# The exponent's shift of an attention: a row of the score product, or the exponential's bias

## The chip, the cores and the metric

The kernel runs on one core of a Trainium2 chip. The metric is the device time of one execution in microseconds (us). Before the change three runs took 1814.53, 1815.71 and 1815.79 us; their median is 1815.71 us. Durations in this text come from one further execution that the hardware profiler recorded.

## The reference

The input is one image of 256 channels by 64 x 64 positions, that is 4096 tokens of 256 channels. Three things happen to it:

- An attention with 8 heads of 32 channels. Each token is normalised over its channels and projected to q, k and v; q and k are divided by their own lengths; then `attn = softmax(q . k * temperature)` over 4096 keys, and the output is `attn . v`, followed by a projection and a residual addition.
- A layer norm and a gate that chooses 2 of 8 experts for each token.
- The experts, two matrix products with a Gelu between them, weighted and added.

The temperature is one number for each head (all ones in the data given). Since q and k have length one, no score exceeds the head's temperature in size, and the softmax can be computed with a fixed shift in place of the row's maximum: `exp(score + shift)` with `shift = 64 - max(|temperature|, 64)`, which is zero up to a temperature of 64. The sum in the denominator gets the same shift, so that the quotient is the softmax.

## The kernel before, in words

Every engine has its own program, ordered by hand; semaphores join them. There are three phases, and no instruction of one overlaps the next except where written so.

1. `qkv_phase` (to about 141 us): eight blocks of 512 tokens are normalised and projected. q and k are split into a high and a low part, so that three products of the fast 32-bit matmul make one accurate product. The parts go to DRAM (`qk_parts`), and those of head 0 also straight into the SBUF tiles `q_rows` and `k_rows`. v stays in SBUF. The SP engine issues all loads and stores, in program order.
2. `back_phase`, which begins with the attention (141 to about 1254 us) and ends with projection, layer norm, gate and the sorting of tokens to experts.
3. `expert_phase` (from about 1357 us): 37 tiles of 256 token slots go through the experts' products.

In the attention, `k_rows` and `q_rows` hold for each of two heads (the one at work and the next) 128 rows of 4096 tokens. Rows 0 to 95 are the three products of parts: k high, k high, k low against q high, q low, q high. Row 96 of `q_rows` is the shift of the head, rows 97 to 127 are zero, and rows 96 to 127 of `k_rows` are one. So the 128-row product gives the score with the shift already added.

The work of a head is cut into two blocks of 2048 queries (16 blocks in all), and each block into 32 steps of 128 keys. A step has two units of 1024 queries:

- PE multiplies a unit's scores (`scores`, L571, two matmuls of 512 columns) into one of three PSUM buffers (`NS = 3`). It may write a buffer when the exponential of the unit three before it is done (`pe.wait_ge(exp_done, unit - NS + 1)`).
- ACT takes the exponential of a unit from PSUM into `probs` in SBUF (L663), which has six slots of a step each (`NP = 6`).
- PE multiplies a step's `probs` with v (`products`, L583, four column tiles at once, in 32 bits).
- DVE adds the `probs` of the steps in groups of 11, 11 and 10 (L698), and PE sums each group over the keys (`denominators`, L603).
- Once in a block the outputs are copied (ACT L651, L655), turned (PE L611, L618) and divided (DVE L675, L680).

PE's order is written out. Three steps make a round of six units:

```
scores(unit); scores(unit + 1); scores(unit + 2)
products(step - 1)
scores(unit + 3); scores(unit + 4); scores(unit + 5)
products(step); products(step + 1)
```

Ten rounds and two more steps make a block. The denominators and the two turns stand behind fixed steps, at the end of `products`.

The shift is computed on DVE in `qkv_phase` for 8 heads on 8 partitions (L394 to L400) and spread over 512 columns (`shift_rows`). SP then waits for it and for two memsets of GpSimd (L212, L214, which fill rows 96 to 127), and issues sixteen small DMAs: eight into the DRAM tensor `shift`, eight into row 96 for head 0. `attention` loads a head's q and k rows with six DMAs, of which the sixth (L553) brings the row of the shift (`LOADS = 6 * DMA`).

Of the kernel before, what the change touches and what calls it, by code (L numbers as in the profile page):

```python
# [6 lines left out]
F32 = mybir.dt.float32  # L7
# [14 lines left out]
P = 128  # L22
# [28 lines left out]
    return sb, ps, sem  # L51


def qkv_phase(nc, x, w_qkv_t, temperature, qk_dram, shift_dram, v_sb, k_rows, q_rows):

# [17 lines left out]
    with ExitStack() as ctx:  # L75
# [3 lines left out]
        mean_ones = sb("mean_ones", [P, P], F32)  # L79
        eps_c = sb("eps_c", [P, 1], F32)  # L80
        temp_row = sb("temp_row", [P, NH], F32)
        temp_col = sb("temp_col", [HEADS, 1], F32)
        temp_neg = sb("temp_neg", [HEADS, 1], F32)
        temp_abs = sb("temp_abs", [HEADS, 1], F32)
        shift_col = sb("shift_col", [HEADS, 1], F32)
        shift_zero = sb("shift_zero", [HEADS, TB], F32)
        shift_rows = sb("shift_rows", [HEADS, TB], F32R)
        x_blk = sb("x_blk", [P, 2, CC, TB], F32)
        x_cen = sb("x_cen", [P, CC, TB], F32)
        x_parts = sb("x_parts", [P, 2, 2, CC, TB], F32R)  # L90
# [20 lines left out]
        temp_loaded = sem("temp_loaded")  # L111
        consts_set = sem("consts_set")
        ident_set = sem("ident0_set")
        rows_set = sem("rows_set")
        shift_step = sem("shift_step")
        shift_stored = sem("shift_stored")
        shift_loaded = sem("shift_loaded")
        mean_ready = sem("mean_ready")
        w_high_ready = sem("w_high_ready")
        w_low_ready = sem("w_low_ready")  # L120
# [39 lines left out]
        @block.sync  # L160
        def _(sp):
            for buffer_stored in stored:
                sp.sem_inc(buffer_stored, START)
            sp.dma_start(x_blk[:, 0], x_blocks[:, :, 0:TB]).then_inc(x_loaded[0], DMA)
            sp.dma_start(w_qkv[:], w_view).then_inc(w_loaded, DMA)
            sp.dma_start(x_blk[:, 1], x_blocks[:, :, TB:2 * TB]).then_inc(x_loaded[1], DMA)
            sp.dma_start(temp_col[:], temperature).then_inc(temp_loaded, DMA)
            sp.dma_start(temp_row[:, 0:HEADS], temperature.rearrange("h a -> a h").to_broadcast([P, HEADS])
                         ).then_inc(temp_loaded, DMA)
            sp.wait_ge(shift_step, 4)  # L170
            sp.wait_ge(rows_set, 2)
            for n in range(NB):
                sp.dma_start(shift_dram[:, n * TB:(n + 1) * TB].bitcast(F32), shift_rows[:].bitcast(F32)
                             ).then_inc(shift_stored, DMA)
                sp.dma_start(q_rows[3 * D:3 * D + 1, 0, n * TB:(n + 1) * TB].bitcast(F32),
                             shift_rows[0:1].bitcast(F32)).then_inc(shift_loaded, DMA)

            def store(i, u):
                tokens = bass.ds((2 * i + u) * TB, TB)
                for kind, rows in enumerate((q_rows, k_rows)):  # L180

                    sp.wait_ge(low_ready, START + 2 * Q * (2 * i + u) + 2 * (Q - 1) + kind + 1)
                    for c in range(CC):
                        dst = qk_dram[kind, :, c * P:(c + 1) * P, tokens]
                        sp.dma_start(dst.rearrange("s p t -> p s t").bitcast(F32),
                                     parts[:, u, kind, c].bitcast(F32)).then_inc(stored[u], DMA)
                    for r, part in enumerate(ROW_PARTS[kind]):
                        sp.dma_start(rows[r * D:(r + 1) * D, 0, tokens].bitcast(F32),
                                     parts[0:D, u, kind, 0, part].bitcast(F32)).then_inc(stored[u], DMA)

            with sp.Fori(0, NB // 2 - 1) as i:
                for u in range(2):
                    sp.wait_ge(cen_ready, 2 * i + u + 1)
                    sp.dma_start(x_blk[:, u], x_blocks[:, :, bass.ds((2 * i + u + 2) * TB, TB)]
                                 ).then_inc(x_loaded[u], DMA)
                    store(i, u)
            for u in range(2):
                store(NB // 2 - 1, u)
            for buffer_stored in stored:
                sp.wait_ge(buffer_stored, START + DMA * STORES * NB // 2)  # L200
            sp.wait_ge(shift_stored, DMA * NB)
            sp.wait_ge(shift_loaded, DMA * NB)

        @block.gpsimd
        def _(pool):
            nc.gpsimd.memset(ident[:], 0.0).then_inc(ident_set, 1)
            pool.wait_ge(ident_set, 1)
            nc.gpsimd.affine_select(out=ident[:], in_=ident[:], compare_op=ALU.not_equal, fill=1.0, base=0,
                                    pattern=[[-1, P]], channel_multiplier=1).then_inc(ident_set, 1)

            pool.wait_ge(ident_set, 2)
            nc.gpsimd.memset(q_rows[3 * D:, :].bitcast(F32), 0.0).then_inc(rows_set, 1)  # L212
            pool.wait_ge(rows_set, 1)
            nc.gpsimd.memset(k_rows[3 * D:, :].bitcast(F32), 1.0).then_inc(rows_set, 1)  # L214

        @block.tensor
        def _(pe):
# [149 lines left out]
        def _(dve):  # L367
# [2 lines left out]
            nc.vector.memset(mean_ones[:], 1.0 / C).then_inc(consts_set, 1)  # L370
            nc.vector.memset(eps_c[:], LN_C_EPS).then_inc(consts_set, 1)
            nc.vector.memset(temp_row[:, HEADS:], 1.0)
            nc.vector.memset(shift_zero[:], 0.0)

            def center(i, u):

# [5 lines left out]
            def x_low(i, u):  # L382
# [7 lines left out]
                                    ).then_inc(w_low_ready, 1)  # L390
            x_low(0, 0)

            dve.wait_ge(temp_loaded, DMA * 2)
            nc.vector.tensor_scalar(temp_neg[:], temp_col[:], -1.0, None, ALU.mult).then_inc(shift_step, 1)  # L394
            dve.wait_ge(shift_step, 1)
            nc.vector.tensor_tensor(temp_abs[:], temp_col[:], temp_neg[:], ALU.max).then_inc(shift_step, 1)
            dve.wait_ge(shift_step, 2)
            nc.vector.tensor_scalar(shift_col[:], temp_abs[:], EXP_SAFE, -1.0, ALU.max, ALU.mult).then_inc(shift_step, 1)
            dve.wait_ge(shift_step, 3)
            nc.vector.tensor_scalar(shift_rows[:], shift_zero[:], shift_col[:], EXP_SAFE, ALU.add, ALU.add  # L400
                                    ).then_inc(shift_step, 1)

            def low(n, u, q):
                for kind in range(2):
# [84 lines left out]
TS = TB // P  # L489


def attention(nc, sem, psum, ident, ones, qk_dram, shift_dram, v_sb, k_rows, q_rows, probs, group_sum, out_raw,
              den_raw, rden, out_all, marks):
    STEPS = SB * KT
    HALVES = 2
# [42 lines left out]
    out_ready = sem("out_ready")  # L538
    consts_set, ident_set = marks
    head_loaded = [even_loaded, odd_loaded]  # L540
    LOADS = 6 * DMA

    def sync(sp):
        def load(h):
            u = h % 2
            for rows, part in ((0, 0), (D, 0), (2 * D, 1)):
# [3 lines left out]
                         qk_dram[0, :, h * D:(h + 1) * D, :].bitcast(F32)).then_inc(head_loaded[u], DMA)  # L550
            sp.dma_start(q_rows[2 * D:3 * D, u].bitcast(F32),
                         qk_dram[0, 0, h * D:(h + 1) * D, :].bitcast(F32)).then_inc(head_loaded[u], DMA)
            sp.dma_start(q_rows[3 * D:3 * D + 1, u].bitcast(F32),  # L553
                         shift_dram[h:h + 1, :].bitcast(F32)).then_inc(head_loaded[u], DMA)

        load(1)
        for h in range(2, HEADS):
# [3 lines left out]
    def tensor(pe):  # L561
        def scores(unit):
# [6 lines left out]
            for j in range(HQ // TB):  # L569
                q0 = (s * QB + half * (HQ // TB) + j) * TB  # L570
                mm = nc.tensor.matmul(ps_s[:, unit % NS, j * TB:(j + 1) * TB],  # L571
                                      k_rows[:, h % 2, kt * P:(kt + 1) * P], q_rows[:, h % 2, q0:q0 + TB],
                                      start=True, stop=True)
            mm.then_inc(s_ready, 1)

# [70 lines left out]
    def scalar(act):  # L646
# [10 lines left out]
        for unit in range(UNITS * NSB):  # L657
            m, half = unit // HALVES, unit % HALVES
            if half == 0 and m >= NP:
# [1 line left out]
                act.wait_ge(add_done, adds_with(m - NP))  # L661
            act.wait_ge(s_ready, unit + 1)
            nc.scalar.activation(probs[:, m % NP, half * HQ:(half + 1) * HQ], ps_s[:, unit % NS],  # L663
                                 ACT.Exp).then_inc(exp_done, 1)
            if unit >= UNITS and unit % UNITS == COPY_OUT_AFTER:
                copy_output(unit // UNITS - 1)
            if unit >= UNITS and unit % UNITS == COPY_DEN_AFTER:
# [73 lines left out]
    return Late(w_proj, w_gate, b_gate, dump_zero, b1_all, b2_all, w1_first, x_blk, w2_first, w1_raw, w2_raw)  # L741


def back_phase(nc, x_rows, w_proj_t, Wg, bg, W1, b1, W2, b2, qk_dram, shift_dram, tok_dram, out_dram, v_sb, k_rows,
               q_rows, late, ident, gather_idx, scatter_idx, slot_sel, tile_bounds):

    HIGH, LOW = 0, 1
# [11 lines left out]
    with ExitStack() as ctx:  # L759
# [8 lines left out]
        with ExitStack() as attention_only:  # L768
# [102 lines left out]
        tab_ready = sem("tab_ready")  # L871

        attn_sync, attn_tensor, attn_scalar, attn_vector, scores_done, products_done, o_copied, out_ready = attention(
            nc, sem, psum, ident, ones, qk_dram, shift_dram, v_sb, k_rows, q_rows, probs, group_sum, out_raw, den_raw,
            rden, out_all, (consts_set, ident_set))
        block = ctx.enter_context(nc.Block())

# [664 lines left out]
def program(nc, x, x_rows, w_qkv_t, w_proj_t, temperature, Wg, bg, W1, b1, W2, b2, out):  # L1542
    I32 = mybir.dt.int32
    U32 = mybir.dt.uint32
    qk_dram = nc.dram_tensor("qk_parts", [2, 2, C, HW], F32R, kind="Internal").ap()
    shift_dram = nc.dram_tensor("shift", [HEADS, HW], F32R, kind="Internal").ap()
    tok_dram = nc.dram_tensor("tok", [HW, ROW], F32, kind="Internal").ap()
    with ExitStack() as ctx:
        sb, _, _ = allocators(nc, ctx)
        ident = sb("ident", [P, P], F32)  # L1550
        gather_idx = sb("gather_idx", [P, N_COLS], U32)
        scatter_idx = sb("scatter_idx", [P, N_COLS], U32)
        slot_sel = sb("slot_sel", [P, N_COLS, TOP_K], F32)
        tile_bounds = sb("tile_bounds", [P, E + 1], I32)
        with ExitStack() as early:
# [1 line left out]
            k_rows = sb_early("k_rows", [P, 2, HW], F32R)  # L1557
            q_rows = sb_early("q_rows", [P, 2, HW], F32R)
            v_sb = sb_early("v_tokens", [P, KT, C], F32)
            qkv_phase(nc, x, w_qkv_t, temperature, qk_dram, shift_dram, v_sb, k_rows, q_rows)  # L1560
        late = late_tensors(sb)
        back_phase(nc, x_rows, w_proj_t, Wg, bg, W1, b1, W2, b2, qk_dram, shift_dram, tok_dram, out, v_sb, k_rows,
                   q_rows, late, ident, gather_idx, scatter_idx, slot_sel, tile_bounds)
        expert_phase(nc, W1, W2, tok_dram, out, ident, gather_idx, scatter_idx, slot_sel, tile_bounds, late)

# [37 lines left out]
```

## Time and profile before

| What | Value |
|---|---|
| median of three runs | 1815.71 us |
| the profiled execution | 1817.66 us |
| its span, first to last instruction | 1815.8 us |
| PE busy | 1744.0 us, 96% |
| DVE busy | 1464.8 us, 81% |
| ACT busy | 1346.9 us, 74% |
| POOL busy | 238.2 us, 13% |
| granted TensorE clock, mean | 0.977 of full speed |

Busy time is counted where an engine has at least one instruction under way; matmuls overlap each other, so PE counts as busy also where it gives less than its peak. A wait is put down to the instruction that ended it. "PEld" is the weight load of a matmul, which runs beside the matmul before it. A group's "mean" is the duration of one instruction from its start to its end; consecutive instructions of ACT overlap a little, so that the distance from start to start (called the pitch below) is shorter than the duration.

### The profile page before, as it was taken

To read this page: it belongs to the slowest core of one execution; us is meant where nothing else is said; L and a number is where in the kernel's file an instruction comes from. 1 tells how busy PE (TensorE), PEld (TensorE's weight loads), DVE (VectorE), ACT (ScalarE), POOL (GpSimd) and SP (SyncE) were. 2 spreads that over 40 slices of the span, in tenths; PEclk is the share of its full clock that TensorE was granted. 3 is DMA by queue.
4 is the path that set the end of the run, shared out by engine and by line. 5 is a ranking of instruction groups with operands and counts; after the bars stand their busy time and mean duration, and the time that the engine had idled before them with its cause. 6 is when DMAs were issued, how large, how long until landed. Compare 5 with 4: busy or idle time off the path is not lost. (4 is left out here: it accounts for less than half of the span.)

```text
span 1815.8 us, 30457 instructions
## 1 busy us (share of the span) xinstructions
PE 1744.0 (96%) x11420; PEld 1076.0 (59%) x11421; DVE 1464.8 (81%) x1315; ACT 1346.9 (74%) x1812; POOL 238.2 (13%) x242
## 2 busy tenths in 40 slices
PE   7978999999999999999999999999859999999997
PEld 5863444444444444444444444445759999999997
DVE  5877999999999999999999999999765555455543
ACT  4547889888888888888888898895246665655543
POOL 3000000000000000000000000000004454445544
PEclk9998999999999999999999999999859999999998
DMA  2663002002002002002002002003414433344223
GB/s 98 215 212 96 4 1 64 7 1 63 8 1 62 10 1 60 11 1 59 12 1 58 13 1 83 1 1 117 162 46 98 91 68 82 70 93 93 44 44 42
DMA packets 59742, 99.56 MB, mean 55 GB/s; under 512 B 11061, under 2 KB 41525, under 8 KB 58165
## 3 DMA queue, kind: packets, MB, share of 16 engines
q1 hardware_dynamic: 45244, 78.21, 14.8%
q0 software_dynamic: 14400, 20.01, 6.7%
q8 instruction: 65, 1.06, 0.3%
q14 instruction: 33, 0.27, 0.1%
HBM read 59.75 MB, written 35.29 MB: 52 GB/s over the span
## 5 line engine op out<-in xcount | busy, mean ns | idle before, releaser
L663 ACT ACTIVATE probs<-psum 128x1024 f32<-128x1024 f32 x1024 | 967.7, 1036 | 129.7 <-PE psum L571 123.9
L698 DVE TENSOR_TENSOR group_sum<-group_sum,probs 128x2048 f32<-128x2048 f32 x416 | 953.4, 2292 | 41.9 <-ACT probs L663 1.4
L571 PE MATMUL psum<-q_rows,k_rows 128*128 128x512 f32 x2048 | 594.8, 418 | 11.0 <-POOL ident L923 11.0
L571 PEld LDWEIGHTS psum<-q_rows,k_rows 128*128 128x128 f32 x2048 | 350.8, 188 | 372.4 <-ACT probs L663 302.6
L583 PE MATMUL psum<-probs,v_tokens 128*32 128x512 f32 x4096 | 513.0, 601 | 0.0
L1463 ACT ACTIVATE h_raw<-ps_h,b_cur 128x256 f32<-128x256 f32 x296 | 122.3, 464 | 159.5 <-PE ps_h L1414 157.3
L583 PEld LDWEIGHTS psum<-probs,v_tokens 128*32 128x32 f32 x4096 | 98.7, 108 | 223.0 <-issue 169.4
L1513 DVE TENSOR_TENSOR h_parts<-h_raw,h_parts 128x512 fp32r<-128x512 f32 x148 | 102.3, 692 | 133.6 <-ACT h_parts L1468 133.5
L926 POOL MEMSET dump_zero<- 128x512 f32 x1 | 0.5, 530 | 970.4 <-PE psum L571 970.4
L1368 POOL DMA_INDIRECT out<-y,s_cols x74 | 119.7, 1618 | 61.7 <-DVE y L1528 35.6
L1414 PE MATMUL ps_h<-xt_parts,w_first 128*128 128x256 f32 x960 | 120.7, 285 | 1.9 <-DVE xt_parts L1500 1.5
L1414 PEld LDWEIGHTS ps_h<-xt_parts,w_first 128*128 128x128 f32 x960 | 118.4, 191 | 2.7 <-issue 2.7
L1426 PE MATMUL ps_y<-w_first,h_parts 128*128 128x256 f32 x960 | 118.2, 282 | 0.0
L1426 PEld LDWEIGHTS ps_y<-w_first,h_parts 128*128 128x128 f32 x960 | 114.5, 188 | 0.0
L698 DVE TENSOR_TENSOR group_sum<-probs 128x2048 f32<-128x2048 f32 x48 | 109.6, 2283 | 5.6 <-ACT probs L663 5.6
L1414 PE MATMUL ps_h<-xt_parts,w_parts 128*128 128x256 f32 x816 | 100.7, 282 | 0.0
L1426 PE MATMUL ps_y<-w_parts,h_parts 128*128 128x256 f32 x816 | 100.7, 282 | 0.0
L1468 ACT ACTIVATE h_parts<-h_raw 128x512 fp32r<-128x512 f32 x148 | 93.6, 632 | 7.6
L1414 PEld LDWEIGHTS ps_h<-xt_parts,w_parts 128*128 128x128 f32 x816 | 99.1, 188 | 0.0
L1426 PEld LDWEIGHTS ps_y<-w_parts,h_parts 128*128 128x128 f32 x816 | 97.5, 188 | 0.0
L1524 DVE TENSOR_TENSOR y_bias<-ps_y,b_all 128x512 f32<-128x512 f32 x37 | 25.5, 690 | 82.4 <-PE ps_y L1426 82.4
L1346 POOL DMA_INDIRECT x_slots<-tok,g_cols x74 | 75.8, 1024 | 42.3 <-POOL g_cols L1354 30.7
(172 smaller groups left out, 1036.6 us busy)
## 6 DMA issues: line engine op xcount, KB each, us to landing
qk_parts<-parts SPq DMA_DIRECT2D x32, 512.0 KB, 3.4
w_raw<-W SPq DMA_DIRECT2D x16, 1024.0 KB, 5.6
k_rows<-qk_parts SPq DMA_DIRECT2D x21, 512.0 KB
q_rows<-qk_parts SPq DMA_DIRECT2D x7, 1024.0 KB
x_blk<-x SPq DMA_DIRECT2D x8, 512.0 KB, 3.7
x_blk<-x_rows SPq DMA_DIRECT2D x8, 512.0 KB, 5.5
out<-x_res SPq DMA_DIRECT2D x8, 512.0 KB, 3.2
tok<-x_tok SPq DMA_DIRECT2D x8, 512.0 KB, 3.4
```

Source lines behind the costliest of these rows:

```text
L571: mm = nc.tensor.matmul(ps_s[:, unit % NS, j * TB:(j + 1) * TB], k_rows[:, h % 2, kt * P:(kt + 1) * P], q_rows[:, h % 2, q0:q0 + TB], star ...
L583: mm = nc.tensor.matmul(ps_o[j * D:(j + 1) * D, :], v_sb[:, kt, h * D:(h + 1) * D], probs[:, m % NP, j * TB:(j + 1) * TB], start=kt == 0, ...
L663: nc.scalar.activation(probs[:, m % NP, half * HQ:(half + 1) * HQ], ps_s[:, unit % NS], ACT.Exp).then_inc(exp_done, 1)
L698: nc.vector.tensor_tensor(group_sum[:, (NG * n + g) % 2], first, probs[:, m % NP], ALU.add).then_inc(add_done, 1)
L1346: nc.gpsimd.indirect_dma_start(out=x_slots[:, c], out_offset=None, in_=tok_dram[:, :], in_offset=bass.IndirectOffsetOnAxis(ap=columns[:, c ...
L1368: nc.gpsimd.indirect_dma_start(out=acc_dram[:, :], out_offset=bass.IndirectOffsetOnAxis(ap=s_cols[:, c:c + 1], axis=0), in_=y[:, c], in_of ...
L1414: mm = nc.tensor.matmul(ps_h[:, jb, k], w1[u][:, a, c, j * P:(j + 1) * P], xt[:, b, c], start=n == 0, stop=n == CC * len(TERMS) - 1)
L1426: mm = nc.tensor.matmul(ps_y[:, s], h[:, a, j, s * P:(s + 1) * P], w2[u][:, b, j], start=j == 0 and n == 0 and s == 0, stop=j == HJ - 1 an ...
L1463: last = nc.scalar.activation(h_raw[:, jb % 2, k], ps_h[:, jb, k], ACT.Gelu, bias=b1_cur[:, u, j:j + 1])
L1468: nc.scalar.activation(h[:, HIGH, jb * PAIR:(jb + 1) * PAIR], h_raw[:, jb % 2], ACT.Copy).then_inc(h_high, 1)
L1513: nc.vector.tensor_tensor(h[:, LOW, jb * PAIR:(jb + 1) * PAIR], h_raw[:, jb % 2], h[:, HIGH, jb * PAIR:(jb + 1) * PAIR].bitcast(F32), ALU. ...
L1524: nc.vector.tensor_tensor(y_bias[:], ps_y[:], b2_all[:, bass.ds(e, 1)].to_broadcast([P, CH, C]), ALU.add).then_inc(bias_added, 1)
```

## The change

The shift is no longer a row of the product. It is computed on all 128 partitions as a tile of 8 columns, one for each head, and given to the exponential as its bias, one number for each partition. The score product contracts 96 rows in place of 128. What goes: the two memsets of GpSimd, the sixteen small DMAs with SP's two waits ahead of them, a load of the temperature, a memset and the tiles for the shift, the DRAM tensor, and the sixth load of a head. The new tile takes 32 bytes of every partition, and the tiles behind it move by as much.

```diff
@@ qkv_phase
             sp.dma_start(x_blk[:, 1], x_blocks[:, :, TB:2 * TB]).then_inc(x_loaded[1], DMA)
-            sp.dma_start(temp_col[:], temperature).then_inc(temp_loaded, DMA)
             sp.dma_start(temp_row[:, 0:HEADS], temperature.rearrange("h a -> a h").to_broadcast([P, HEADS])
                          ).then_inc(temp_loaded, DMA)
-            sp.wait_ge(shift_step, 4)
-            sp.wait_ge(rows_set, 2)
-            for n in range(NB):
-                sp.dma_start(shift_dram[:, n * TB:(n + 1) * TB].bitcast(F32), shift_rows[:].bitcast(F32)
-                             ).then_inc(shift_stored, DMA)
-                sp.dma_start(q_rows[3 * D:3 * D + 1, 0, n * TB:(n + 1) * TB].bitcast(F32),
-                             shift_rows[0:1].bitcast(F32)).then_inc(shift_loaded, DMA)
...
-            pool.wait_ge(ident_set, 2)
-            nc.gpsimd.memset(q_rows[3 * D:, :].bitcast(F32), 0.0).then_inc(rows_set, 1)
-            pool.wait_ge(rows_set, 1)
-            nc.gpsimd.memset(k_rows[3 * D:, :].bitcast(F32), 1.0).then_inc(rows_set, 1)
...
-            nc.vector.tensor_scalar(shift_col[:], temp_abs[:], EXP_SAFE, -1.0, ALU.max, ALU.mult).then_inc(shift_step, 1)
+            nc.vector.tensor_scalar(temp_low[:], temp_abs[:], EXP_SAFE, -1.0, ALU.max, ALU.mult).then_inc(shift_step, 1)
             dve.wait_ge(shift_step, 3)
-            nc.vector.tensor_scalar(shift_rows[:], shift_zero[:], shift_col[:], EXP_SAFE, ALU.add, ALU.add
-                                    ).then_inc(shift_step, 1)
+            nc.vector.tensor_scalar(shift[:], temp_low[:], EXP_SAFE, None, ALU.add)
@@ attention
-    LOADS = 6 * DMA
+    LOADS = 5 * DMA
+    SCORE_ROWS = 3 * D
...
-            sp.dma_start(q_rows[3 * D:3 * D + 1, u].bitcast(F32),
-                         shift_dram[h:h + 1, :].bitcast(F32)).then_inc(head_loaded[u], DMA)
...
-                                      k_rows[:, h % 2, kt * P:(kt + 1) * P], q_rows[:, h % 2, q0:q0 + TB],
+                                      k_rows[0:SCORE_ROWS, h % 2, kt * P:(kt + 1) * P],
+                                      q_rows[0:SCORE_ROWS, h % 2, q0:q0 + TB],
...
             nc.scalar.activation(probs[:, m % NP, half * HQ:(half + 1) * HQ], ps_s[:, unit % NS],
-                                 ACT.Exp).then_inc(exp_done, 1)
+                                 ACT.Exp, bias=shift[:, m // STEPS:m // STEPS + 1]).then_inc(exp_done, 1)
```

SP's program at the start of `qkv_phase` before the change, where the sixteen small DMAs (L173 and L175 in turn, three pairs of the eight shown) stand between the first loads and the loop over the blocks:

```order
3 L166 DMA x_blk<-x 128x2x512
4 L167 DMA temp_col<-temperature 8x1
5 L168 DMA temp_row<-temperature 128x8
6 L173 DMA shift<-shift_rows 8x512
7 L175 DMA q_rows<-shift_rows 1x16x32
8 L173 DMA shift<-shift_rows 8x512
9 L175 DMA q_rows<-shift_rows 1x16x32
10 L173 DMA shift<-shift_rows 8x512
11 L175 DMA q_rows<-shift_rows 1x16x32
```

The same place of SP's program after the change (line numbers are those of the changed kernel):

```order
3 L160 DMA x_blk<-x 128x2x512
4 L161 DMA temp_row<-temperature 128x8
5 L177 UNCONDITIONAL_BRANCH
6 L177 ISA
7 L180 ISA
8 L180 DMA x_blk<-x 128x2x512
```

The load of the third block of x, the first instruction of the loop, now follows the load of the temperature with only the loop's entry between them.

ACT's program at the start of the attention, before the change (`psum` holds the scores, `out_raw` is the copy of the outputs, `den_raw` that of the denominators):

```order
96 L663 ACT_TABLE_LOAD
97 L663 ACTIVATE probs<-psum 128x1024 x67
98 L651 ACTIVATE out_raw<-psum 128x512
99 L663 ACTIVATE probs<-psum 128x1024 x9
100 L655 ACTIVATE den_raw<-psum 128x512
```

And after it:

```order
96 L641 ACT_TABLE_LOAD
97 L641 ACTIVATE probs<-psum,shift 128x1024 x67
98 L629 ACTIVATE out_raw<-psum 128x512
99 L641 ACTIVATE probs<-psum,shift 128x1024 x9
100 L633 ACTIVATE den_raw<-psum 128x512
```

ACT's order is unchanged; each of the 1024 exponentials now reads `shift` as a second operand.

## Rows read from the trace of the kernel before

**Rows 1.** Windows: the attention; busy us and instructions of each engine, clock, DMA.
```profile
141.00:1254.00 1113.00, 1111.98 (x6642) 473.76 (x6643) 1065.24 (x495) 981.90 (x1056) 1.03 (x3) 1.00 0.10 24
```

**Rows 2.** Lines by form: costliest groups; busy us, mean ns, idle before, releaser.
```profile
L663 ACT ACTIVATE probs<-psum 128x1024 f32<-128x1024 f32 x1024 | 967.7, 1036 | 129.7 <-PE psum L571 123.9 <-DVE group_sum L698 4.8
L571 PEld LDWEIGHTS psum<-q_rows,k_rows 128*128 128x128 f32 x2048 | 350.8, 188 | 372.4 <-ACT probs L663 302.6 <-DVE ones L1054 11.3 <-issue 6.7
```

**Rows 3.** Timeline of ACT, one block: start, us, engine, line, operands, count, idle before.
```profile
561.42 0.61 ACT L651 ACTIVATE out_raw<-psum 128x512 f32<-128x512 f32 x1
...
571.86 5.74 ACT L663 ACTIVATE probs<-psum 128x1024 f32<-128x1024 f32 x6 [0.18 <-PE psum L571]
...
597.88 5.61 ACT L663 ACTIVATE probs<-psum 128x1024 f32<-128x1024 f32 x6 [0.67 <-PE psum L571]
604.15 5.61 ACT L663 ACTIVATE probs<-psum 128x1024 f32<-128x1024 f32 x6 [0.67 <-PE psum L571]
...
630.81 0.62 ACT L651 ACTIVATE out_raw<-psum 128x512 f32<-128x512 f32 x1
```

**Rows 4.** Timeline of PE in the same block: a round without and one with a stall.
```profile
574.00 1.64 PE L571 MATMUL psum<-q_rows,k_rows 128*128 128x512 f32 x6
...
597.02 1.67 PE L571 MATMUL psum<-q_rows,k_rows 128*128 128x512 f32 x6
...
599.62 1.91 PE L571 MATMUL psum<-q_rows,k_rows 128*128 128x512 f32 x6
601.45 1.92 PE L583 MATMUL psum<-probs,v_tokens 128*32 128x512 f32 x16
603.30 1.66 PE L571 MATMUL psum<-q_rows,k_rows 128*128 128x512 f32 x6
```

**Rows 5.** Timeline of the weight loads: scores waiting for an exponential, first and last, and one.
```profile
152.38 0.30 PEld L571 LDWEIGHTS psum<-q_rows,k_rows 128*128 128x128 f32 x2 [0.32 <-ACT probs L663]
...
600.78 0.30 PEld L571 LDWEIGHTS psum<-q_rows,k_rows 128*128 128x128 f32 x2 [0.41 <-ACT probs L663]
...
1245.08 0.30 PEld L571 LDWEIGHTS psum<-q_rows,k_rows 128*128 128x128 f32 x2 [0.42 <-ACT probs L663]
```

**Rows 6.** Timeline of DVE in the same block: nine additions, and the next.
```profile
590.16 21.47 DVE L698 TENSOR_TENSOR group_sum<-group_sum,probs 128x2048 f32<-128x2048 f32 x9
611.54 2.28 DVE L698 TENSOR_TENSOR group_sum<-probs 128x2048 f32<-128x2048 f32 x1
```

**Rows 7.** Lines by form, ACT: activations with and without a per-partition operand.
```profile
L1463 ACT ACTIVATE h_raw<-ps_h,b_cur 128x256 f32<-128x256 f32 x296 | 122.3, 464 | 159.5 <-PE ps_h L1414 157.3 <-DVE h_parts L1513 1.9
L311 ACT ACTIVATE parts<-ps_turn 128x512 fp32r<-128x512 f32 x32 | 17.4, 597 | 3.9 <-PE ps_turn L245 3.9
L1047 ACT ACTIVATE col_tok<-col_hot,tok_f 128x82 fp32r<-128x82 f32 x56 | 15.1, 350 | 8.1 <-DVE col_hot L1223 7.5
L338 ACT ACTIVATE v_tokens<-ps_v,rstd 128x256 f32 x24 | 10.1, 480 | 2.5 <-PE ps_v L267 2.5
L331 ACT ACTIVATE root<-sum_sq 128x32 f32<-128x32 f32 x16 | 3.7, 233 | 3.7 <-DVE sum_sq L417 3.7
L326 ACT ACTIVATE std<-ps_stat,eps_c 128x4 f32<-128x4 f32 x8 | 2.1, 264 | 4.4 <-PE ps_stat L234 4.3
```

**Rows 8.** Timeline of ACT: pairs of the same activation, back to back.
```profile
36.83 0.84 ACT L338 ACTIVATE v_tokens<-ps_v,rstd 128x256 f32 x2 [0.38 <-PE ps_v L267]
42.12 1.08 ACT L311 ACTIVATE parts<-ps_turn 128x512 fp32r<-128x512 f32 x2
...
1506.88 0.82 ACT L1463 ACTIVATE h_raw<-ps_h,b_cur 128x256 f32<-128x256 f32 x2
```

**Rows 9.** Timeline of the first 50 us: DVE's first sums, the third block of x.
```profile
20.79 1.22 DVE L417 TENSOR_REDUCE sum_sq<-sq 128x32 f32<-128x1024 f32 x1 [5.07 <-ACT sq L320]
...
24.77 0.43 SPq L194 DMA_DIRECT2D x_blk<-x  x1
...
36.46 1.88 PE L227 MATMUL ps_stat<-x_blk,mean_ones 128*128 128x512 f32 x4
```

More of the change, by code:

```diff
@@ L51, in allocators, with qkv_phase @@
     return sb, ps, sem
-def qkv_phase(nc, x, w_qkv_t, temperature, qk_dram, shift_dram, v_sb, k_rows, q_rows):
+def qkv_phase(nc, x, w_qkv_t, temperature, qk_dram, shift, v_sb, k_rows, q_rows):
     x_blocks = x.rearrange("(c p) t -> p c t", p=P)
@@ L81, in qkv_phase @@
         temp_row = sb("temp_row", [P, NH], F32)
[L82 to L87, printed above, removed]
+        temp_neg = sb("temp_neg", [P, HEADS], F32)
+        temp_abs = sb("temp_abs", [P, HEADS], F32)
+        temp_low = sb("temp_low", [P, HEADS], F32)
         x_blk = sb("x_blk", [P, 2, CC, TB], F32)
@@ L113, in qkv_phase @@
         ident_set = sem("ident0_set")
-        rows_set = sem("rows_set")
         shift_step = sem("shift_step")
-        shift_stored = sem("shift_stored")
-        shift_loaded = sem("shift_loaded")
         mean_ready = sem("mean_ready")
@@ L200, in _ @@
                 sp.wait_ge(buffer_stored, START + DMA * STORES * NB // 2)
-            sp.wait_ge(shift_stored, DMA * NB)
-            sp.wait_ge(shift_loaded, DMA * NB)
         @block.gpsimd
@@ L372, in _ @@
             nc.vector.memset(temp_row[:, HEADS:], 1.0)
-            nc.vector.memset(shift_zero[:], 0.0)
             def center(i, u):
@@ L391, in _ @@
             x_low(0, 0)
-            dve.wait_ge(temp_loaded, DMA * 2)
-            nc.vector.tensor_scalar(temp_neg[:], temp_col[:], -1.0, None, ALU.mult).then_inc(shift_step, 1)
+            dve.wait_ge(temp_loaded, DMA)
+            nc.vector.tensor_scalar(temp_neg[:], temp_row[:, 0:HEADS], -1.0, None, ALU.mult).then_inc(shift_step, 1)
             dve.wait_ge(shift_step, 1)
-            nc.vector.tensor_tensor(temp_abs[:], temp_col[:], temp_neg[:], ALU.max).then_inc(shift_step, 1)
+            nc.vector.tensor_tensor(temp_abs[:], temp_row[:, 0:HEADS], temp_neg[:], ALU.max).then_inc(shift_step, 1)
             dve.wait_ge(shift_step, 2)
-            nc.vector.tensor_scalar(shift_col[:], temp_abs[:], EXP_SAFE, -1.0, ALU.max, ALU.mult).then_inc(shift_step, 1)
+            nc.vector.tensor_scalar(temp_low[:], temp_abs[:], EXP_SAFE, -1.0, ALU.max, ALU.mult).then_inc(shift_step, 1)
             dve.wait_ge(shift_step, 3)
-            nc.vector.tensor_scalar(shift_rows[:], shift_zero[:], shift_col[:], EXP_SAFE, ALU.add, ALU.add
-                                    ).then_inc(shift_step, 1)
+            nc.vector.tensor_scalar(shift[:], temp_low[:], EXP_SAFE, None, ALU.add)
             def low(n, u, q):
@@ L489, with attention @@
 TS = TB // P
-def attention(nc, sem, psum, ident, ones, qk_dram, shift_dram, v_sb, k_rows, q_rows, probs, group_sum, out_raw,
+def attention(nc, sem, psum, ident, ones, qk_dram, shift, v_sb, k_rows, q_rows, probs, group_sum, out_raw,
               den_raw, rden, out_all, marks):
@@ L741, in late_tensors, with back_phase @@
     return Late(w_proj, w_gate, b_gate, dump_zero, b1_all, b2_all, w1_first, x_blk, w2_first, w1_raw, w2_raw)
-def back_phase(nc, x_rows, w_proj_t, Wg, bg, W1, b1, W2, b2, qk_dram, shift_dram, tok_dram, out_dram, v_sb, k_rows,
+def back_phase(nc, x_rows, w_proj_t, Wg, bg, W1, b1, W2, b2, qk_dram, shift, tok_dram, out_dram, v_sb, k_rows,
                q_rows, late, ident, gather_idx, scatter_idx, slot_sel, tile_bounds):
@@ L873, in back_phase @@
         attn_sync, attn_tensor, attn_scalar, attn_vector, scores_done, products_done, o_copied, out_ready = attention(
-            nc, sem, psum, ident, ones, qk_dram, shift_dram, v_sb, k_rows, q_rows, probs, group_sum, out_raw, den_raw,
+            nc, sem, psum, ident, ones, qk_dram, shift, v_sb, k_rows, q_rows, probs, group_sum, out_raw, den_raw,
             rden, out_all, (consts_set, ident_set))
@@ L1545, in program @@
     qk_dram = nc.dram_tensor("qk_parts", [2, 2, C, HW], F32R, kind="Internal").ap()
-    shift_dram = nc.dram_tensor("shift", [HEADS, HW], F32R, kind="Internal").ap()
     tok_dram = nc.dram_tensor("tok", [HW, ROW], F32, kind="Internal").ap()
@@ L1550, in program @@
         ident = sb("ident", [P, P], F32)
+        shift = sb("shift", [P, HEADS], F32)
         gather_idx = sb("gather_idx", [P, N_COLS], U32)
@@ L1559, in program @@
             v_sb = sb_early("v_tokens", [P, KT, C], F32)
-            qkv_phase(nc, x, w_qkv_t, temperature, qk_dram, shift_dram, v_sb, k_rows, q_rows)
+            qkv_phase(nc, x, w_qkv_t, temperature, qk_dram, shift, v_sb, k_rows, q_rows)
         late = late_tensors(sb)
-        back_phase(nc, x_rows, w_proj_t, Wg, bg, W1, b1, W2, b2, qk_dram, shift_dram, tok_dram, out, v_sb, k_rows,
+        back_phase(nc, x_rows, w_proj_t, Wg, bg, W1, b1, W2, b2, qk_dram, shift, tok_dram, out, v_sb, k_rows,
                    q_rows, late, ident, gather_idx, scatter_idx, slot_sel, tile_bounds)
```

## The prediction

> **What bounds the kernel now.** I read the windows first. The attention runs from 141 to 1254 us, 1113 of 1816 us, and in it PE is busy all the time at the full granted clock (1.00, the 2.4 GHz level), DVE 96% and ACT 88% [rows 1]. A busy PE says little, since its instructions overlap, so the groups come next: the exponential sits idle 123.9 us for the scores of PE, and the weight loads of the scores sit idle 302.6 us in front of an exponential [rows 2]. Each waits for the other; that is a loop, and the timeline shows which. The chain that ended last reaches back no further than the expert phase, which the change does not touch, so it is not used.
>
> Take the round of the attention at 597.9 us. ACT starts six exponentials, one after the other in 5.61 us [rows 3]. With a duration of 1.036 us [rows 2] the pitch is (5.61 - 1.036) / 5 = 0.915 us. PE may write the sixth unit's scores only when the third exponential has freed its PSUM buffer: 597.88 + 2 x 0.915 + 1.036 = 600.75 us, and at 600.78 us the weight load of those scores starts after an idle of 0.41 us put down to `probs` [rows 5]. The products follow at 601.45, the next round's scores at 603.30 [rows 4], the next exponential at 604.15 [rows 3]. So the loop is 2.90 us from the first exponential to the freed buffer, 0.67 us for the sixth unit, 1.85 us of products, 0.85 us from scores to exponential: 6.27 us, which is the distance of the two groups of six [rows 3]. Two pitches and one duration of the exponential stand in it.
>
> Not every round closes that way. Where PE also has denominators or turns between the two halves of a round, the scores come late enough. At 571.86 us the third exponential is done at 571.86 + 1.83 + 1.04 = 574.73 us, the second half's scores start at 574.00 [rows 3, 4], and the sixth unit would come two thirds of 1.6 us later, at 575.06: a slack of 0.33 us. I counted the stalls of the scores of the form in [rows 5] (two loads after an idle of 0.32 to 0.43 us): 98 from 152.38 to 1245.08 us, eight in the first block and six in each of the other fifteen.
>
> DVE runs at the same rate. Nine additions start in 611.54 - 590.16 = 21.38 us, 2.376 us each [rows 6]; 29 of them make 68.9 us of a block's 69.39 us (from one copy of the outputs to the next) [rows 3], and the rest is one reciprocal and one division. A faster PE or ACT would gain nothing here, a slower one shows at once.
>
> **The change, part by part.**
>
> *The exponential gets a second operand.* The trace has no exponential with a per-partition operand, so it is bounded by other activations. Without one: two copies of 512 elements take 1.08 us [rows 8] with a duration of 0.597 us [rows 7], a pitch of 0.483; with the exponential's 0.915 at 1024 that is 0.844 ns per element, hence a pitch of 0.267 us at 256 elements, and in the same way a duration of 0.597 - 256 x 0.857 ns = 0.378 us. With one, at 256 elements: the Gelu with its bias takes 0.464 us and 0.82 us for two, the scaled copy of v 0.480 and 0.84 us [rows 7, 8], both a pitch of 0.36 us. So the operand adds 0.09 us to the pitch and 0.09 to 0.10 us to the duration: it is not hidden behind the activation before. Lower bound: a square root of 4 elements with its bias takes 0.264 us, one of 32 elements without 0.233 us [rows 7], which less 28 elements is 0.209, so 0.055 us more. Upper bound: seven scaled copies of 82 elements; 15.1 us for eight such runs is 1.89 us a run, a pitch of (1.89 - 0.35) / 6 = 0.256 us against 0.120 from the line above, 0.136 us more, from SBUF instead of PSUM. A gain is excluded, since the instruction reads one operand more and nothing less. I take 0.09 us, from the Gelu and the copy of v, which like the exponential go from PSUM to SBUF.
>
> In a stalled round the loop grows by two pitches and a duration, 3 x 0.09 = 0.27 us, to 6.54 us; six pitches of 1.005 us are 6.03 us, so ACT itself still keeps pace. In a round with a turn 0.27 us stays under the slack of 0.33 us and costs nothing, likewise in rounds with denominators, which wait longer. The sum is 98 x 0.27 = 26.5 us. With 0.055 us it is 98 x 0.165 = 16 us. With 0.136 us it is 98 x 0.41 = 40 us, and the rounds with turns stall too: two in each of 15 blocks, each 0.08 us of wait and 0.14 us of restart (the sixth unit's 0.67 us against a third of 1.6 us), another 7 us.
>
> ScalarE: Activation LUTs, a page of the Trainium skill, says under "What ACT_TABLE_LOAD costs" that each per-partition pointer operand adds about 93 ns to an ACTIVATE; it speaks against this change, and by it the sum would be an estimate of 98 x 0.279 = 27.3 us. The rows of this trace agree at 256 elements; no row has the exponential itself with the operand.
>
> *The product contracts 96 rows instead of 128.* No matmul of the trace has less than 128 rows, so I bound it: nothing, or a quarter off the loads and the streaming of the scores. 512 columns still pass through the array, and 128 columns of weights are still loaded, so I take nothing. The quarter is a rival below. TensorE: Matmul & The Clock Gate, a page of the Trainium skill, says under "LDWEIGHTS (loading the stationary operand)" that the time of a load goes by its columns and not by the contraction dimension, which would make this part zero; no run here shows it yet.
>
> *SP's sixteen DMAs, its two waits and GpSimd's memsets go.* SP then issues the load of the third block of x as soon as the first is centred, not at 24.77 us. But PE takes that block at 36.46 us, without a wait [rows 9], so it was there in time before. No other engine waits for the memsets. Nothing is gained, and I know of nothing behind these DMAs that is late: 0.
>
> *DVE's four small instructions on the shift* become four on 128 x 8 elements. They stand in front of an idle of 5.07 us, which ends with the first squares of ACT [rows 9]: 0. If that cover were gone they would cost at most what they now take, about 2 us.
>
> *The sixth load of a head* goes; the loads for a head are issued a whole head ahead, two blocks of 69 us, and PE waits for none: 0. The 32 bytes by which the other tiles move have no row that prices them; I take 0.
>
> **Sum.** The profiled execution took 1817.66 us, its span 1815.8 and 1.9 us around it. 1817.66 + 26.5 = 1844.2 us; the median of the three runs lies 1.95 us below the profiled one, so I predict 1842 us by the median, 1.5% slower. The likeliest case alone, with 0.08 to 0.11 us, gives 1839 to 1848 us.
>
> **Rivals.**
>
> *The operand is hidden between neighbours.* If the read of the bias overlaps the exponential before, the pitch stays at 0.915 us and only the one duration in the loop grows: 98 x 0.09 = 9 us, 1824.5 us. If the duration hides it as well, 1816 us. For it: the exponentials stand in longer uninterrupted rows than any activation with an operand in the trace. Against it: the pairs of Gelu and of v, where the second instruction starts later, too [rows 8].
>
> *Not slower: the scores become cheaper.* Place: the two scores units in the loop, 0.67 us and a third of 1.6 us. If weight load and streaming went with the rows, a quarter of 1.20 us is 0.30 us, which outweighs the 0.27 us, and the loop closes as before. The point from which it decides: 22% off the scores. The time would then be that of before, 1815 to 1816 us and not less, because DVE needs its 68.9 us of additions in each block. For it: a quarter of the array's rows does nothing any more. Against it: neither the columns streamed nor the columns loaded are fewer.
>
> *The operand costs more on an exponential.* Beyond 0.11 us (a third of the slack) the rounds with turns stall as well; at the upper bound of 0.136 us the sum is 47 us, 1863 us. For it: the small copies in [rows 7]. Against it: these are not from PSUM.
>
> *The change doesn't reach the time at all*, because DVE sets the pace and the loop only fits itself to it. For it: DVE's additions fill the block to 0.5 us. Against it: the stalls of 0.41 us are all put down to `probs`, and the loop's parts add up without a wait for DVE. The time would be 1816 us.
>
> **How the numbers follow.** Chances: the forecast 0.74; hidden in the pitch 0.09 (1824.5); hidden altogether, or DVE sets the pace 0.06 (1816); cheaper scores 0.06 (1815 to 1816); dearer operand 0.05 (up to 1863). The range reaches from the case hidden in the pitch, 1824, to halfway between the likeliest and the dear case, 1853; about 0.15 is left out. A measurement of this kernel can tell 0.2% (3.6 us) from no change. Faster by more would need cheaper scores and a gain outside the attention: 0.03. Within 0.2%: 0.09. Slower: 0.88.
>
> **What would show it.** The exponential's mean goes from 1036 to about 1126 ns, and six of them from 5.61 to 6.15 us. The idle of 0.41 us in front of the sixth unit's load grows to about 0.68 us, the loop to 6.54 us and the block from 69.39 to about 71.0 us; DVE begins to wait for `probs`, some 1.6 us a block. The matmuls and loads of the scores keep 188 ns and the unstalled 1.6 us for six; the attention still begins at 141 us and the phases behind it keep their lengths. I am wrong if the exponentials' pitch does not move, if the scores' loads get shorter, or if the block stays at 69.4 us.

## The result and the profile after

The changed kernel took 1848.86 us (median of four runs, 1847.79 to 1849.38) against 1815.75 us before: a ratio of 1.0181, with a 95% interval of 1.0164 to 1.0199. It is slower by 33.1 us; 26.5 us were forecast.

The groups of the changed kernel, as in [rows 2] (busy us and mean ns of one, idle before and who ended it), with the first additions of DVE's groups:

```profile
L641 ACT ACTIVATE probs<-psum,shift 128x1024 f32<-128x1024 f32 x1024 | 1054.2, 1120 | 76.9 <-PE psum L548 75.4
L548 PE MATMUL psum<-q_rows,k_rows 96*128 96x512 f32 x2048 | 603.0, 421 | 34.3 <-ACT probs L641 23.3
L548 PEld LDWEIGHTS psum<-q_rows,k_rows 96*128 96x128 f32 x2048 | 342.1, 188 | 412.2 <-ACT probs L641 341.0
L676 DVE TENSOR_TENSOR group_sum<-probs 128x2048 f32<-128x2048 f32 x48 | 109.9, 2289 | 28.8 <-ACT probs L641 27.8
```

The exponential went from 1036 to 1120 ns. A weight load of 96 rows takes the 188 ns of one of 128 rows. PE and DVE now wait for exponentials (23.3 and 27.8 us in these rows), while ACT waits less for PE than in [rows 2].

ACT in one block, which answers to [rows 3]:

```profile
571.67 0.60 ACT L629 ACTIVATE out_raw<-psum 128x512 f32<-128x512 f32 x1
...
582.15 6.14 ACT L641 ACTIVATE probs<-psum,shift 128x1024 f32<-128x1024 f32 x6
588.69 6.14 ACT L641 ACTIVATE probs<-psum,shift 128x1024 f32<-128x1024 f32 x6 [0.40 <-PE psum L548]
595.24 6.14 ACT L641 ACTIVATE probs<-psum,shift 128x1024 f32<-128x1024 f32 x6 [0.41 <-PE psum L548]
601.79 3.12 ACT L641 ACTIVATE probs<-psum,shift 128x1024 f32<-128x1024 f32 x3 [0.41 <-PE psum L548]
...
643.01 0.62 ACT L629 ACTIVATE out_raw<-psum 128x512 f32<-128x512 f32 x1
```

A block is 643.01 - 571.67 = 71.34 us, against 69.39. Six exponentials take 6.14 us, a pitch of (6.14 - 1.12) / 5 = 1.004 us against 0.915. The round from 595.24 to 601.79 is 6.55 us.

PE in a round with a turn (from 582.89) and in a stalled one (from 594.39), which answers to [rows 4]:

```profile
582.89 1.06 PE L561 MATMUL psum<-probs,v_tokens 128*32 128x512 f32 x8
583.89 0.66 PE L589 MATMUL psum<-ident,den_raw 128*128 128x128 f32 x4
584.30 1.76 PE L548 MATMUL psum<-q_rows,k_rows 96*128 96x512 f32 x6
...
594.39 1.66 PE L548 MATMUL psum<-q_rows,k_rows 96*128 96x512 f32 x6
...
596.97 1.21 PE L548 MATMUL psum<-q_rows,k_rows 96*128 96x512 f32 x4
598.41 0.73 PE L548 MATMUL psum<-q_rows,k_rows 96*128 96x512 f32 x2 [0.23 <-ACT probs L641]
```

Its weight loads in the same two rounds, which answer to [rows 5]:

```profile
585.33 0.30 PEld L548 LDWEIGHTS psum<-q_rows,k_rows 96*128 96x128 f32 x2 [0.29 <-ACT probs L641]
...
598.41 0.30 PEld L548 LDWEIGHTS psum<-q_rows,k_rows 96*128 96x128 f32 x2 [0.67 <-ACT probs L641]
```

The idle ahead of the sixth unit's loads grew from 0.41 to 0.67 us, and PE, whose rows showed no gap there before [rows 4], has one of 0.23 us. The round with a turn, which had no such idle, now has one of 0.29 us.

Where the 30.2 us between the two spans (1815.8 and 1846.0) lie: the attention, from its first scores to its last copy of outputs, took 1253.66 - 142.01 = 1111.7 us before and 1282.90 - 138.78 = 1144.1 us after, 32.5 us more. The phase ahead of it was 3.2 us shorter, and what follows 0.9 us longer.

### The profile page after: what moved, and what is told of

It reads as the page before. It is cut to its first block and busy times, and to the rows that moved or that the text cites. A ratio compares the mean times of both kernels' runs of the same rounds, so it can differ in the third digit from the quotient of the medians.

```text
span 1846.0 us, 30428 instructions
## 1 busy us (share of the span) xinstructions
PE 1753.9 (95%) x11420; PEld 1068.2 (58%) x11421; DVE 1465.8 (79%) x1314; ACT 1432.3 (78%) x1812; POOL 225.4 (12%) x240
## 5 line engine op out<-in xcount | busy, mean ns | idle before, releaser
L641 ACT ACTIVATE probs<-psum,shift 128x1024 f32<-128x1024 f32 x1024 | 1054.2, 1120 | 76.9 <-PE psum L548 75.4
L548 PE MATMUL psum<-q_rows,k_rows 96*128 96x512 f32 x2048 | 603.0, 421 | 34.3 <-ACT probs L641 23.3
L548 PEld LDWEIGHTS psum<-q_rows,k_rows 96*128 96x128 f32 x2048 | 342.1, 188 | 412.2 <-ACT probs L641 341.0
L676 DVE TENSOR_TENSOR group_sum<-probs 128x2048 f32<-128x2048 f32 x48 | 109.9, 2289 | 28.8 <-ACT probs L641 27.8
```

The source lines that it names most:

```text
L676: nc.vector.tensor_tensor(group_sum[:, (NG * n + g) % 2], first, probs[:, m % NP], ALU.add).then_inc(add_done, 1)
```

## Experiments

Theory 1: the operand makes each exponential 0.084 us longer and 0.089 us later than the one before, and the loop between PE and ACT passes that on to the block. Its rivals: the loss comes from the 96 rows or the moved tiles; ACT's throughput and not the loop is the bound; the loop was the only bound before, and DVE only followed it.

### e1: only the operand, added to the kernel before

```diff
+        none = sb("none", [P, HEADS], F32)
...
+            nc.vector.memset(none[:], 0.0)
...
-                                 ACT.Exp).then_inc(exp_done, 1)
+                                 ACT.Exp, bias=none[:, m // STEPS:m // STEPS + 1]).then_inc(exp_done, 1)
```

> The kernel before with one thing added: the exponential reads a per-partition bias from a tile of zeros. The product keeps its 128 rows and the shift's row, DMAs and memsets stay. Theory 1 (the operand lengthens the exponential, and the loop between PE and ACT passes that on): the exponential's mean goes from 1036 to about 1120 ns, a block of the attention from 69.39 to 71.3 us, the time to 1815.7 + 33 = about 1849 us, and a little above the changed kernel, 1850 to 1853 us, since the first phase keeps its length (attention from 142 us, not from 138.8). Rival (the 96-row product or the moved tiles brought the loss): 1814 to 1818 us.

1847.22 us, ratio 1.0175 (1.0158 to 1.0192). Its exponentials:

```profile
L664 ACT ACTIVATE probs<-psum,none 128x1024 f32<-128x1024 f32 x1024 | 1053.9, 1120 | 76.5 <-PE psum L572 75.4 <-DVE group_sum L699 0.8 <-issue 0.2
```

1120 ns as in the changed kernel, and blocks of 71.3 us. The operand alone brings the whole loss. One number missed: I expected 1850 us or more, because I took the 3.2 us of the first phase for an effect of the change. This kernel has the first phase of before, and its attention starts at 139.81 us, so that was scatter.

### e2: the changed kernel without the operand

```diff
-                                 ACT.Exp, bias=shift[:, m // STEPS:m // STEPS + 1]).then_inc(exp_done, 1)
+                                 ACT.Exp).then_inc(exp_done, 1)
```

> The changed kernel without the bias: the exponential has its immediate zero again (the shift is computed and not applied; it is zero for these temperatures). The product has 96 rows. Theory 1: the exponential is back at 1036 ns, a block at 69.4 us, and the time is that of before less the 3.2 us by which the first phase became shorter, 1811 to 1814 us; the matmuls and loads of the scores stay at about 420 and 188 ns. Rival A (the rows or the moved tiles brought the loss): 1845 to 1850 us. Rival B (96 rows do make the scores cheaper, hidden so far behind the longer exponential): below 1811 us, loads of the scores below 188 ns.

1814.51 us, ratio 0.9995 (0.9985 to 1.0004).

```profile
L641 ACT ACTIVATE probs<-psum 128x1024 f32<-128x1024 f32 x1024 | 967.4, 1035 | 129.2 <-PE psum L548 125.1 <-DVE group_sum L676 2.9
L548 PE MATMUL psum<-q_rows,k_rows 96*128 96x512 f32 x2048 | 594.1, 418 | 11.0 <-POOL ident L901 11.0
L548 PEld LDWEIGHTS psum<-q_rows,k_rows 96*128 96x128 f32 x2048 | 350.7, 188 | 371.6 <-ACT probs L641 302.0 <-DVE ones L1032 11.3 <-issue 6.7
```

The time, the 418 ns of the matmuls and the 188 ns of the loads are those of [rows 2] and of before: everything that the change removes, a quarter of the contracted rows, sixteen DMAs, two memsets and a load for each head, is together worth nothing that can be measured. The median lies above the 1811 to 1814 us expected, for the reason given at e1.

### e3 and e4: the waiting scores later in PE's order

The same edit, in the changed kernel (e3) and in the kernel before (e4):

```diff
                 scores(unit + 4)
-                scores(unit + 5)
                 products(step)
+                scores(unit + 5)
                 products(step + 1)
```

> The changed kernel with one step of PE's order moved: the products of the round's first step stand before the sixth unit's scores, not after them, so that the sixth unit comes 0.93 us later and no longer waits for the third exponential. Theory 1 (the loop bounds, not ACT's throughput): the stalls in front of the sixth unit go, a block falls from 71.3 us to between DVE's 69.4 and 69.9 us, the time to 1814 to 1825 us. Rival (ACT's throughput bounds, since it is busy 93% of the attention): unchanged, 1845 to 1850 us.

> The kernel before with the same move in PE's order. If DVE's additions hold the block at 69.3 us, as the prediction says, the stalls of PE vanish, but DVE and the waits for it take their place: 1813 to 1816 us. Rival (the loop alone set the pace and DVE only fitted itself to it): the 98 stalls of 0.25 us go, 1790 to 1800 us.

1857.03 us, ratio 1.0226 (1.0209 to 1.0244), and 1853.80 us, ratio 1.0213 (1.0196 to 1.0230): both numbers missed. A round of e4 on PE, from 615.45 to 621.81 us:

```profile
615.45 1.65 PE L571 MATMUL psum<-q_rows,k_rows 128*128 128x512 f32 x6
617.03 1.06 PE L583 MATMUL psum<-probs,v_tokens 128*32 128x512 f32 x8
618.03 1.20 PE L571 MATMUL psum<-q_rows,k_rows 128*128 128x512 f32 x4
619.15 1.06 PE L583 MATMUL psum<-probs,v_tokens 128*32 128x512 f32 x8
620.15 0.73 PE L571 MATMUL psum<-q_rows,k_rows 128*128 128x512 f32 x2
620.81 1.06 PE L583 MATMUL psum<-probs,v_tokens 128*32 128x512 f32 x8
621.81 1.65 PE L571 MATMUL psum<-q_rows,k_rows 128*128 128x512 f32 x6
```

The stalls are gone, as meant, but the round takes 6.36 us. From start to start, six scores in a row take 1.58 us here, four and two 1.12 + 0.66; two products in a row take 1.85 us in [rows 4], one and one 1.00 + 1.00. One more change between the two kinds costs 0.35 us a round, more than the stall that it removes, which is 6.27 us less 1.58 + 1.00 + 1.58 + 1.85 = 0.26 us; rounds that had no stall pay it in full, and a block of e4 takes 71.8 us. So neither run tests what it was meant to test by its time, and e4 says nothing on DVE. The pair says something on the loop: in this order, in which no unit waits for the third exponential, the operand costs 1857.03 - 1853.80 = 3.2 us, not 33. It does not exclude that the longer exponentials are too many for ACT, since both runs are slower than the changed kernel. The rows of the changed kernel above do: six pitches of 1.004 us are 6.02 us of a round of 6.55, and ACT idles 0.41 us ahead of each such group.

### e5 and e7: a shorter exponential, and with it shorter additions

Both start from the kernel before. e5 leaves out 128 of 1024 columns of the exponential; e7 in addition 256 of 2048 columns in all additions but the first of each group. Neither computes the attention in full.

```diff
+            wide = HQ if m < NP else 896
-            nc.scalar.activation(probs[:, m % NP, half * HQ:(half + 1) * HQ], ps_s[:, unit % NS],
+            nc.scalar.activation(probs[:, m % NP, half * HQ:half * HQ + wide], ps_s[:, unit % NS, 0:wide],
                                  ACT.Exp).then_inc(exp_done, 1)
...
+                wide = QB * TB if k == 1 else 1792
-                nc.vector.tensor_tensor(group_sum[:, (NG * n + g) % 2], first, probs[:, m % NP], ALU.add
-                                        ).then_inc(add_done, 1)
+                nc.vector.tensor_tensor(group_sum[:, (NG * n + g) % 2, 0:wide], first[:, 0:wide],
+                                        probs[:, m % NP, 0:wide], ALU.add).then_inc(add_done, 1)
```

> The kernel before, whose exponentials (after the first six steps) cover 896 of a unit's 1024 columns; the other 128 keep old values. The exponential becomes about 0.107 us shorter in duration and pitch, more than the operand added, with the opposite sign. If DVE's additions hold the block as the prediction says, DVE's 69.3 us remain: 1812 to 1816 us. Rival (the loop alone sets the pace): the 98 stalls go, a block takes PE's own 68.0 us, 1790 to 1796 us.

> As the kernel before with exponentials of 896 columns, and DVE's additions but the first of each group on 1792 of 2048 columns, 0.27 us less for each of 26 a block. If PE with ACT and DVE are two bounds of nearly the same size, only both together gain: a block falls to PE's own 68.0 us (six unstalled scores 1.59, 1.00, 1.58 and products 1.86 in ten rounds, two steps more, denominators and turns), the time to 1790 to 1796 us. Rival (DVE was no bound): the same time as with the shorter exponentials alone.

e5: 1816.43 us, ratio 1.0004 (0.9995 to 1.0014), although its exponentials take 921 ns and no row of its scores shows a stall after the first block. DVE in e5:

```profile
587.78 21.46 DVE L699 TENSOR_TENSOR group_sum<-group_sum,probs 128x2048 f32<-128x2048 f32 x9
609.15 2.29 DVE L699 TENSOR_TENSOR group_sum<-probs 128x2048 f32<-128x2048 f32 x1
611.55 19.07 DVE L699 TENSOR_TENSOR group_sum<-group_sum,probs 128x2048 f32<-128x2048 f32 x8
630.53 2.29 DVE L699 TENSOR_TENSOR group_sum<-probs 128x2048 f32<-128x2048 f32 x1
```

It adds without a gap, and holds the block near 69.4 us. e7: 1792.01 us, ratio 0.9865 (0.9849 to 0.9882), blocks of 67.9 us, PE's own 68.0. Shorter exponentials gain nothing alone and 24 us once DVE gives way, so DVE is a bound of the kernel before. The shorter additions alone were not run, so that the loop is a second bound of the same size rests on the rounds above: the operand's 0.27 us takes a stalled round from 6.27 to 6.55 us, so the loop had no slack to take it up.

### e6: the changed kernel, its exponential cut to the length of before

```diff
+            wide = HQ if m < NP else 920
```

(and the two slices as in e5; 104 columns of each exponential are left out.)

> The changed kernel, operand and 96 rows kept, with exponentials of 920 of 1024 columns (after the first six steps), so that their duration is that of before: 1.120 - 104 x 0.84 ns = 1.033 us. Theory 1 (all of the loss is the exponential's duration and pitch, passed on by the loop): 1813 to 1818 us, the exponential's mean 1030 to 1036 ns, blocks of 69.3 to 69.4 us. Rival (the operand costs somewhere else as well, such as a later end that the semaphores see): 1825 us or more at the same mean duration.

1817.80 us, ratio 1.0009 (0.9999 to 1.0018), exponentials of 1031 ns, blocks of 69.44 us. With the operand in place but the duration of before, the time of before returns to 0.1%.

### e8: two operands

```diff
+            nc.vector.memset(none[:], 0.0)
+            nc.vector.memset(one[:], 1.0)
...
-                                 ACT.Exp).then_inc(exp_done, 1)
+                                 ACT.Exp, bias=none[:, m // STEPS:m // STEPS + 1],
+                                 scale=one[:, 0:1]).then_inc(exp_done, 1)
```

> The kernel before with two per-partition operands, a bias of zeros and a scale of ones: twice the dose. Theory 1 with the measured step of 0.084 us in duration and 0.089 in pitch for each operand: duration 1.204, pitch 1.093 us; the stalled rounds grow by 0.52 us, the rounds with turns by about 0.39, and around the two copies of a block ACT itself becomes the bound (six pitches and a copy, 7.03 us): 1880 to 1900 us. Rival (operands are fetched together, the second is free): 1846 to 1850 us.

1894.31 us, ratio 1.0427 (1.0410 to 1.0444), in the range expected. ACT between two copies:

```profile
601.41 47.70 ACT L665 ACTIVATE probs<-psum,none,one 128x1024 f32<-128x1024 f32 x42
...
650.10 6.69 ACT L665 ACTIVATE probs<-psum,none,one 128x1024 f32<-128x1024 f32 x6 [0.99 <-PE psum L573]
```

The first row must not be read as 42 exponentials without a wait: a row of the timeline joins instructions across short gaps. ACT's busy time in the same stretch, in one round of it and in a round with a copy of the outputs (from and to, length, busy us and instructions, clock, DMA):

```profile
601.41:649.11 47.70, 46.92 (x43) 1.00 0.08 19
615.08:621.90 6.82, 6.69 (x6) 1.00 0.14 31
661.57:668.59 7.02, 7.02 (x8) 1.00 0.01 2
```

ACT idles 0.13 us in the round, and PE's weight loads wait for an exponential in it:

```profile
618.53 0.30 PEld L573 LDWEIGHTS psum<-q_rows,k_rows 128*128 128x128 f32 x2 [0.80 <-ACT probs L665]
```

The six exponentials of 650.10 us give a pitch of (6.69 - 1.22) / 5 = 1.09 us, with a duration of 1217 ns. So the second operand costs 0.097 us in duration and 0.09 us in pitch, as much as the first. The loop is still the bound of most rounds, 6.82 us against 6.27, which is 0.55 us more (0.52 was expected), and ACT itself is the bound in the rounds with a copy, where it has no idle time in 7.02 us (7.03 was expected).

## Why the prediction was right, and where it missed

*The bound.* Right. The loop of [rows 3 to 5], two pitches and a duration of the exponential, 0.67, 1.85 and 0.85 us, was forecast at 6.54 us and is 6.55. That DVE stands beside it as a second bound was shown by e5 and e7.

*The operand's price.* 0.09 us was taken from the Gelu and the copy of v in [rows 7, 8]; it is 0.084 us in duration and 0.089 in pitch. The Trainium skill's page ScalarE: Activation LUTs, under "What ACT_TABLE_LOAD costs", gives about 93 ns for each per-partition operand; the rows here agree to 0.01 us for the first operand and for the second (e8).

*The rows, the DMAs, the memsets.* Forecast as nothing, and e2 measures nothing. The rule of TensorE: Matmul & The Clock Gate in the Trainium skill, under "LDWEIGHTS (loading the stationary operand)", that a weight load's time goes by its columns, holds: 188 ns with 96 rows and with 128.

*The sum.* 26.5 us were forecast and the attention grew by 32.5. The step that failed is the slack of the rounds with turns: I put it at 0.33 us, more than 0.27, and so at no cost. I measured it to the start of the sixth unit's matmul. But what waits is its weight load, and loads run ahead. The loads of that round of the kernel before:

```profile
573.97 1.23 PEld L571 LDWEIGHTS psum<-q_rows,k_rows 128*128 128x128 f32 x6
```

Six loads in 1.23 us of 0.19 each start 0.21 us apart, so the fifth, the sixth unit's first, starts at 574.80 us; the third exponential ends at 574.73. The slack of the load was 0.07 us, not 0.33.

In the changed kernel both rounds with turns stall (the 0.29 us above) and grow from 578.26 - 571.86 = 6.40 to 588.69 - 582.15 = 6.54 us. That is the length of the loop, which any round has once it stalls, so of the 0.27 us only 6.40 - 6.27 = 0.13 us was covered and 0.14 us was not. The sixth unit's matmuls, which start with its loads at 585.33 us, hardly come later for it: 3.18 us into the round, where the prediction had 575.06 - 571.86 = 3.20 before. What is lost is that the loads ran ahead; this is the restart of 0.14 us that the prediction charged in its dear case alone.

Twice 0.14 us in 15 blocks is 4.2 us; with 98 x 0.27 = 26.5 that is 30.7 of the 32.5 us. Most of the rest is in the first block, which grew by 4.0 us (from 72.4 to 76.4 us to its first copy) where its eight stalls explain 2.2: PE waits for each exponential there until the loop has filled. Of the 1.8 us left, 0.8 us is the clock. The first products, before and after (length, busy us and instructions of each engine, clock, DMA):

```profile
146.85:148.71 1.86, 1.86 (x18) 0.42 (x17) 1.66 (x1) 1.86 (x3) 0.00 (x0) 1.00 1.23 264
144.34:146.99 2.65, 2.65 (x18) 0.52 (x17) 2.55 (x2) 1.81 (x2) 0.00 (x0) 0.69 0.97 198
```

PE had stood idle for 11 us ahead of the attention in both kernels, and the granted clock was at 0.50 (the 1.2 GHz level) when it began; in the changed kernel it was still there for part of these products. In e1, with 1.00 at the same place, the first block grew by 3.0 us. The 0.9 us behind the attention were not followed.

*The first phase* was 3.2 us shorter, against a forecast of nothing. It scatters: in six kernels with the first phase of before the attention started at 139.0 to 142.0 us, in four with that of the changed kernel at 138.4 to 140.0 us. In the slowest of them ACT waits for the projection's weights until 8.24 us, in the changed kernel until 6.55. A difference of about 1 us between the two kinds stays possible.

*The rivals.* An operand hidden in the pitch, cheaper scores and no effect at all are excluded by e1 and e2. The dear operand beyond 0.11 us did not occur, but its mechanism, the rounds with turns, did.

## What to carry to other kernels

An operand that seems free (a bias in place of an extra row) has a price per instruction; times 1024 and passed through a loop, it outweighed everything it saved, because the saved work had been hidden. Where engines wait for each other, count how many pitches and durations of the changed instruction stand in the loop, and measure the slack of the other rounds to the instruction that holds the wait, here the weight load and not the matmul behind it. Before hoping for a gain, look for a second engine at the same rate: relieving one of two equal bounds gains nothing.

## What was not expected of the hardware

One more change between scores on the full array and the products on four column tiles costs PE 0.35 us a round (e4). A second per-partition operand of an activation costs as much again as the first: 0.097 us after 0.084 in duration, 0.09 after 0.089 in pitch (e8). A weight load that has to wait costs a round 0.14 us although the matmuls behind it start hardly later.
